# A graph-attention edge softmax on one core: scores summed on TensorE, both directions' carries in one round, the end head by head

**Profiler page.** The page is one execution under the profiler, slowest core; times in us unless marked ns, Lnnn a source line. Parts: engine busy times, 40 slices in busy tenths (PEclk is TensorE's granted clock), DMA queues, the critical chain, the costliest instruction groups (busy, mean ns, idle before and its releaser), DMA issues. The chain is left out here.

```text
span 2100.0 us, 34778 instructions
## 1 busy us (share of the span) xinstructions
PE 1684.1 (80%) x8737; PEld 1358.6 (65%) x8738; DVE 1252.8 (60%) x3174; ACT 873.9 (42%) x2435; POOL 957.7 (46%) x1061
## 2 busy tenths in 40 slices
PE   1803996998997991699989989998999682529996
PEld 0602775886776771488777777886777461528886
DVE  4685443554444558566666765666677664736775
ACT  1420563663664650133333323332333376515552
POOL 0205777777777500366645554775555000231112
PEclk9956997998998995699999999999999796559998
DMA  3073112111111100222232236226222530374420
GB/s 81 10 157 94 24 31 57 28 27 25 30 29 21 27 20 0 73 77 85 83 103 72 72 98 188 82 82 144 72 75 72 108 77 24 87 183 142 150 84 23
DMA packets 150896, 153.23 MB, mean 73 GB/s; under 512 B 72421, under 2 KB 124066, under 8 KB 150838
## 3 DMA queue, kind: packets, MB, share of 16 engines
q1 hardware_dynamic: 107396, 84.00, 15.1%
q0 software_dynamic: 41760, 67.94, 13.0%
q10 hardware_dynamic: 1684, 0.65, 0.1%
HBM read 123.35 MB, written 32.44 MB: 74 GB/s over the span
## 5 line engine op out<-in xcount | busy, mean ns | idle before, releaser
L832 POOL DMA_INDIRECT GACC<-sj_dram,idxT x416 | 413.1, 993 | 136.3 <-issue 136.3
L1194 DVE TENSOR_TENSOR GACC<-bank,GACC 125x265 f32 x416 | 179.6, 432 | 224.2 <-PE bank L936 150.8
L843 POOL DMA_INDIRECT G1B<-ft_dram,sidxB x208 | 218.2, 1049 | 88.4 <-issue 47.2
L843 POOL DMA_INDIRECT G0B<-ft_dram,sidxB x208 | 208.0, 1000 | 94.1 <-issue 53.2
L936 PE MATMUL bank<-RSB,PD 128*125 128x265 f32 x832 | 232.7, 398 | 13.4 <-DVE GACC L1194 13.2
L936 PEld LDWEIGHTS bank<-RSB,PD 128*125 128x125 f32 x832 | 149.6, 188 | 70.3 <-DVE GACC L1194 41.2
L1074 ACT ACTIVATE WqTB<-bank 125x256 f32<-125x256 f32 x200 | 74.8, 379 | 236.1 <-PE bank L944 236.1
L1074 ACT ACTIVATE WqTA<-bank 125x256 f32<-125x256 f32 x200 | 74.9, 380 | 141.4 <-PE bank L944 138.5
L1208 DVE TENSOR_REDUCE GACC<-bank 128x96 f32 (+1 forms) x104 | 26.8, 257 | 166.9 <-PE bank L929 166.9
L1084 ACT ACTIVATE WqTB<-bank,nsqB 125x256 f32<-125x256 f32 x200 | 83.9, 470 | 95.7 <-PE bank L944 95.7
L1954 POOL DMA_INDIRECT out_dram<-O,ids x32 | 34.4, 1074 | 187.5 <-DVEq L2114 180.2
(11 more groups left out here) (535 smaller groups left out, 4769.1 us busy)
## 6 DMA issues: line engine op xcount, KB each, us to landing
RBA<-rel_dram SPq DMA_DIRECT2D x104, 125.0 KB
buf_dram<-ZB SPq DMA_DIRECT2D x32, 257.0 KB, 7.5
W1e<-in_L_ffn_w_dram SPq DMA_DIRECT2D x8, 1024.0 KB, 7.1
W2e<-in_L_ffn_w_dram SPq DMA_DIRECT2D x8, 1024.0 KB, 10.7
GACC<-sj_dram,idxT POOLq DMA_INDIRECT x416
BR<-buf_dram POOLq DMA_DIRECT2D x8, 516.0 KB, 7.0
BE<-buf_dram SPq DMA_DIRECT2D x8, 512.0 KB, 4.3
G0B<-ft_dram,sidxB POOLq DMA_INDIRECT x208
```

The lines of the kernel that those rows point to most:

```text
L832: pool.indirect_dma_start(out=SJ[:, u, :], out_offset=None, in_=sj_dram, in_offset=bass.IndirectOffsetOnAxis(ap=idxT[:, u:u + 1], axis=0)) ...
L843: pool.indirect_dma_start(out=G[par][:, k, :], out_offset=None, in_=ft_dram, in_offset=bass.IndirectOffsetOnAxis(ap=sidx[:, par, k:k + 1], ...
L1194: v.tensor_tensor(acc, bank[6 + k % 2][0:R, 0:265], acc, ALU.add).then_inc(o_used, 1)
```

**Starting point.**

| | before |
|---|---|
| median of 3 runs | 2103.62 us (2103.33 to 2105.26) |
| the profiled execution | 2101.7 us, span 2100.0 us |
| mean granted TensorE clock | 0.893 |
| PE busy | 1684.1 us (80%) |
| DVE busy | 1252.8 us (60%) |
| ACT busy | 873.9 us (42%) |
| POOL busy | 957.7 us (46%) |

**Task.**

```python
s_i = jnp.einsum('hnd,hd->nh', logx, att[:, :DH])
s_j = jnp.einsum('hnd,hd->nh', logx, att[:, DH:])
alpha = jax.nn.leaky_relu(s_i[dst] + s_j[src], 0.2)      # edges and self loops
m = jax.ops.segment_max(alpha, dst, num_segments=n)
a = jnp.exp(alpha - m[dst])
ssum = jax.ops.segment_sum(a, dst, num_segments=n)
a = a / jnp.clip(ssum[dst], MIN_NORM)
out = jax.ops.segment_sum(xj * a[:, :, None], dst, num_segments=n)
```

**Patch.** In the softmax block TensorE sums source score, target score and padding penalty in PSUM by matmuls against the identity, and likewise the self loop's score. ScalarE writes a fifth of each score and VectorE takes the larger of the two, so the leaky ReLU comes ahead of the maximum. The ends of both scans go through TensorE in one round. Instead of scanning again with the carries put in, VectorE adds each row's carry to two precomputed masks (HEAD, TAILS) and takes the maximum with the result of the first scans, in 32 operations on 128x128 elements. The subtraction, the exponential, the turning back and the write of AT go head by head; ScalarE writes part of AT, and the self-loop flag is multiplied in as VectorE writes its part. The first weights and the bias columns of the second mixer block are loaded in the softmax block, into buffers that are held across both.

```diff
+        def load_weights(sp, WS, LAST, WoS, g):
+            head_cols = lambda w_: w_.rearrange("(o p) h k -> p o (h k)", p=P)[:, :, PW * g:PW * (g + 1)]
+            last_row = lambda w_: bass.AP(w_.tensor, (D - 1) * 2 * D * PAIRS + PW * g, [[0, P], [1, PW]])
+            sp.dma_start(WS["k"][:], head_cols(Wk)).then_inc(wk_in, 16)
+            sp.dma_start(LAST["k"][:], last_row(Wk)).then_inc(wk_in, 16)
+            sp.dma_start(WS["q"][:], head_cols(Wq)).then_inc(wq_in, 16)
+            sp.dma_start(LAST["q"][:], last_row(Wq)).then_inc(wq_in, 16)
+            for k, b_, loaded in (("k", bk, wk_in), ("q", bq, wq_in)):
+                sp.wait_ge(loaded, 48 * g + 32)
+                sp.dma_start(WS[k][P - 1:P, DT - 1, :], b_.rearrange("h k -> (h k)")[PW * g:PW * (g + 1)].rearrange("(a k) -> a k", a=1)).then_inc(loaded, 16)
+            sp.dma_start(WoS[:], Wo.rearrange("h k d -> (h k) d").rearrange("(c p) d -> p c d", p=P)[:, 4 * g:4 * g + 4, :]).then_inc(wp_in, 16)
...
-                S0, S1 = (mk("S0", [P, DT, PW]), mk("S1", [P, DT, PW])) if first else (early[:, k].rearrange("p (o k) -> p o k", o=DT) for k in range(2))
+                S0, S1 = (mk("S0", [P, DT, PW]), mk("S1", [P, DT, PW])) if first else (S0B, S1B)
...
-                WoS = mk("WoS", [P, 4, D])
+                WoS = mk("WoS", [P, 4, D]) if first else WoSB
...
+                        load_weights(sp, WS, LAST, WoS, g)
+                    if first:
+                        weights(g0)
...
+        held = ExitStack()
+        S0B, S1B = (early[:, k].rearrange("p (o k) -> p o k", o=DT) for k in range(2))
+        LASTB = {k: sb(f"last{k}B", [P, PW], ctx=held) for k in "kq"}
+        WoSB = sb("WoSB", [P, 4, D], ctx=held)
+        bcB = sb("bcB", [P, 16], ctx=held)
...
+            @block.sync
+            def _(sp):
+                with nc.allow_non_contiguous_dma("bias columns"):
+                    sp.dma_start(bcB[:], bv.rearrange("h k -> (h k)").rearrange("(c p) -> p c", p=P)).then_inc(c_in, 16)
+                load_weights(sp, {"k": S0B, "q": S1B}, LASTB, WoSB, 2)
             @block.tensor
             def _(pe):
-                def turn(banks, source):
-                    for h in range(GH):
-                        for b in range(SB):
-                            last = pe.transpose(bank[banks + h][:, b * P:(b + 1) * P], source(b, h), ident[:])
+                def score(to, terms):
+                    for b in range(SB):
+                        out_b = to[:, b * P:(b + 1) * P]
+                        for n_, t_ in enumerate(terms):
+                            left, right = (t_(b), ident[:]) if n_ < 2 else (ident[:], t_(b))
+                            last = pe.matmul(out_b, left, right, start=(n_ == 0), stop=(n_ == len(terms) - 1))
                     last.then_inc(tr, 1)
-                turn(0, lambda b, h: SJ[:, b * P:(b + 1) * P, h])
-                turn(4, lambda b, h: SD[:, b * P:(b + 1) * P, h])
-                pe.wait_ge(ev_v, 1)
-                turn(0, lambda b, h: SD[:, b * P:(b + 1) * P, GH + h])
-                n = 2
-                for k in range(2):
-                    pe.wait_ge(ev_v, n + 1)
-                    if k == 0:
-                        pe.wait_ge(ev_a, 1)
-                    for b in range(SB):
-                        pe.transpose(bank[4][0:GH, b * P:(b + 1) * P], TL[:, b, :], ident[:])
-                        last = pe.transpose(bank[5][0:GH, b * P:(b + 1) * P], ALB[:, b, :], ident[:])
-                    last.then_inc(tr, 1)
-                    pe.wait_ge(ev_v, n + 2)
-                    for b in range(SB):
-                        last = pe.transpose(bank[6][:, b * GH:(b + 1) * GH], CR[:, k + b * P:k + (b + 1) * P], ident[0:GH, 0:GH])
-                    last.then_inc(tr, 1)
-                    n += 2
+                source = lambda h: lambda b: SJ[:, b * P:(b + 1) * P, h]
+                target = lambda k: lambda b: SD[:, b * P:(b + 1) * P, k]
                 def back(bank_, source):
                     for b in range(SB):
                         w = min(P, STEPS - b * P)
                         last = pe.transpose(bank[bank_][:, b * P:b * P + w], source(b)[0:w], ident[0:w, 0:w])
-                    return last
-                pe.wait_ge(ex_done, 1)
+                    last.then_inc(tr, 1)
                 for h in range(GH):
-                    back(h, lambda b: XS[:, h, b * P:(b + 1) * P]).then_inc(tr, 1)
-                pe.wait_ge(ev_v, n + 1)
+                    score(bank[h], (source(h), target(h), lambda b: PEN[:, b, :]))
+                pe.wait_ge(ev_v, 2)
+                for b in range(SB):
+                    last = pe.transpose(bank[4][0:GH, b * P:(b + 1) * P], ALB[:, b, :], ident[:])
+                last.then_inc(tr, 1)
+                back(5, lambda b: FI[:, b * P:(b + 1) * P])
+                for h in range(2):
+                    score(bank[6 + h], (target(h), target(GH + h)))
+                pe.wait_ge(ev_v, 3)
+                for b in range(SB):
+                    pe.transpose(bank[0][0:GH, b * P:(b + 1) * P], TLF[:, b, :], ident[:])
+                    last = pe.transpose(bank[1][0:GH, b * P:(b + 1) * P], TLB[:, b, :], ident[:])
+                last.then_inc(tr, 1)
+                pe.wait_ge(ev_a, 6)
+                for h in range(2, GH):
+                    score(bank[2 + h], (target(h), target(GH + h)))
+                pe.wait_ge(ev_v, 4)
+                for k, carried in enumerate((CRF, CRB)):
+                    for b in range(SB):
+                        last = pe.transpose(bank[2][:, (k * SB + b) * GH:(k * SB + b + 1) * GH], carried[:, k + b * P:k + (b + 1) * P], ident[0:GH, 0:GH])
+                last.then_inc(tr, 1)
                 for h in range(GH):
-                    back(4 + h, lambda b: SS[:, h, b * P:(b + 1) * P]).then_inc(tr, 1)
-                pe.wait_ge(ev_v, n + 2)
-                back(0, lambda b: FI[:, b * P:(b + 1) * P]).then_inc(tr, 1)
+                    pe.wait_ge(ex_done, 2 * h + 1)
+                    back(h, lambda b: XS[:, h, b * P:(b + 1) * P])
+                    pe.wait_ge(ex_done, 2 * h + 2)
+                    back(4 + h, lambda b: SS[:, h, b * P:(b + 1) * P])
             @block.scalar
             def _(act):
-                act.wait_ge(tr, 2)
+                def fifth(buf, h, from_):
+                    act.activation(buf[:, h, :], from_[:], ACT.Copy, scale=0.2).then_inc(ev_a, 1)
                 for h in range(GH):
-                    last = act.activation(SI[:, h, :], bank[4 + h][:], ACT.Copy)
-                last.then_inc(ev_a, 1)
-                act.wait_ge(ex_in, 1)
-                act.activation(XS[:], XS[:], ACT.Exp).then_inc(ex_done, 1)
-                act.activation(SS[:], SS[:], ACT.Exp).then_inc(ex_done, 1)
+                    act.wait_ge(tr, h + 1)
+                    fifth(XS, h, bank[h])
+                act.wait_ge(tr, 5)
+                act.activation(AR[:], bank[4][0:GH, :], ACT.Copy).then_inc(ev_a, 1)
+                act.wait_ge(tr, 6)
+                act.activation(AT[:, :, 2 * GH], bank[5][:, 0:STEPS], ACT.Copy).then_inc(ev_a, 1)
+                for h in range(GH):
+                    act.wait_ge(tr, (7, 8, 10, 11)[h])
+                    fifth(SS, h, bank[(6, 7, 4, 5)[h]])
+                for h in range(GH):
+                    act.wait_ge(ex_in, 2 * h + 1)
+                    act.activation(XS[:, h, :], XS[:, h, :], ACT.Exp).then_inc(ex_done, 1)
+                    act.wait_ge(ex_in, 2 * h + 2)
+                    act.activation(SS[:, h, :], SS[:, h, :], ACT.Exp).then_inc(ex_done, 1)
+                    act.wait_ge(tr, 13 + 2 * h)
+                    act.activation(AT[:, :, h], bank[h][:, 0:STEPS], ACT.Copy).then_inc(ev_a, 1)
             @block.vector
             def _(v):
                 c = dve_steps.on(v)
-                c(v.tensor_copy(D0L[:, 0:SB * P], d0))
-                c(v.memset(D0L[:, 0:SB * P].rearrange("p (b e) -> p b e", b=SB)[:, :, 0:1], -BIG))
-                v.memset(D0L[:, SB * P:], -BIG)
+                def ends(buf, e):
+                    return buf[:].rearrange("p h (b e) -> p h b e", b=SB)[:, :, :, e]
+                def leaky(buf, h, from_, count):
+                    v.wait_ge(ev_a, count)
+                    return v.tensor_tensor(buf[:, h, :], from_, buf[:, h, :], ALU.max)
+                bh = lambda ap: ap.rearrange("p h b -> p b h")
                 v.tensor_reduce(AL[:], D0, AX.X, ALU.min)
                 c(v.tensor_scalar(FI[:], d0, -1.0, None, ALU.is_lt))
-                c(v.tensor_copy(ALB[:], AL[:].unsqueeze(2).to_broadcast([P, SB, GH])))
-                v.wait_ge(tr, 1)
+                v.tensor_copy(ALB[:], AL[:].unsqueeze(2).to_broadcast([P, SB, GH])).then_inc(ev_v, 2)
+                c(v.tensor_copy(D0L[:, 0:SB * P], d0))
+                v.memset(D0L[:, 0:SB * P].rearrange("p (b e) -> p b e", b=SB)[:, :, 0:1], -BIG)
+                c(v.memset(D0L[:, SB * P:], -BIG))
```

(113 more changed lines are left out.)

**After the run.** The edit saved 0.89% of the run time.

The changed kernel takes 2082.70 us (median of 4; 2080.19 to 2085.39), the kernel before 2103.68 us (median of 4). The ratio is 0.9911, with a 95% interval of 0.9889 to 0.9933: 19 to 21 us faster, where 36 us were forecast, and outside the range of 2060 to 2076 us.

The account below looks back on a forecast made before the run. VectorE was taken to bound the softmax block: its chain sums to 45 us instead of 74, 29 us less. The second mixer block's start gives 7 us less: in all 36 us less, 2067.5 us, range 2060 to 2076.

Parts of the forecast that it names:

- one transpose or matmul in about 0.2 us: Softmax block, until the first head's scores are summed and a fifth written: TensorE's price per operation, giving 3 us.
- VectorE as the limit throughout: Softmax block: VectorE, busy 58.0 of 71 us against TensorE's 18.2, sets the length; every microsecond off its chain shortens the kernel.
- until VectorE works on the first head: Start of the softmax block: the first head's scores are summed and a fifth of them written in 3 us.
- four heads and the copies of the ends: Softmax block: per head one operation at 0.62 us and two scans at 1.14 us, 12.6 us with the copies.
- HEAD and TAILS: Softmax block, making the two masks: eight scans of a quarter's length on VectorE, 2.8 us.
- carries: Softmax block: one round of two copies and two scans on 4 partitions, 4.6 us.
- self-loop scores: Softmax block: VectorE's work on the self loops' scores, 2.5 us.
- 32 small operations, with the carries' copy: Softmax block: 32 small VectorE operations at about 0.22 us each, 7 us.
- maximum and subtractions: Softmax block: maximum and two subtractions, three passes of 2.2 us, 7.5 us with the waits between heads.
- what is exposed at the end: End of the softmax block: last head's exponentials, turning and write of AT, 4.5 us where 13.1 us stood before.
- the early loads: Start of the second mixer block: weights loaded ahead leave VectorE's four preparing operations, 2.3 us of 9.5: 7 us less.
- a lower granted clock through the second mixer block: Second mixer block: the clock recovers later and stays lower, 5% of nearly 800 us, about 2108 us; slower given 0.02.

**Why the forecast had the direction right and twice the size.**

**The main cause: TensorE became the limit of the block, for its strided weight loads.** The block shrank from 74.1 to 60.3 us, 14 us instead of the 29 forecast. TensorE sums each head's scores by full-precision matmuls against the identity. They read their left operand from the buffer at every 4th or 8th element, 16 or 32 bytes apart, and a weight load (the load of that operand) of that kind took 0.23 us at the full clock, against 0.11 to 0.12 us for one of contiguous columns. With the operands taken from contiguous columns and nothing else changed (the scores are then in the wrong places), the same 216 matmul records took 31.9 us of TensorE instead of 46.1, the block 49.8 us and the kernel 2073.1 us instead of 2082.7. At half the clock four such strided loads took 0.94 us (782.20 to 783.14) against 0.93 us at the full one, while a contiguous load went from 0.11 to 0.21 us: the pace of the strided ones does not follow TensorE's clock. The Trainium skill, Advanced Engine Details and Errata, section SBUF Cachelines, says that accesses which each hit another 16-byte line pay a penalty; the matmul loads here agree, at twice the time. The transposes don't: with the same strides they took 0.13 us each at the full clock (8 in 1.17 us, of which the last is 0.27 us), and why they are spared no run shows. The trace before has only transposes on these columns, so its row gives no hint of the price of the matmuls:

```profile
789.12 2.05 PE L1300 MATMUL bank<-ident,GACC 128*128 128x128 f32 x16 [0.56 <-DVE XS L1359]
```

**The step that failed first: "one transpose or matmul in about 0.2 us", and with it VectorE as the limit throughout.** The forecast set 3 us until the first head was ready, then let VectorE set the pace with about 3 us a head, and priced no wait behind. At 0.2 us the 12 matmuls of a head would take 2.4 us and hold nobody up. Measured were 0.39 us for a matmul at the full clock (4.65 us for 12): it is two loads and two multiplications in the trace, so a head is 24 records, 16 of them strided. The first head, for the most part at half the clock, took 5.5 us (780.90 to 786.38). The trace before shows the doubling to whoever counts. This row of its timeline (kernel before, second mixer block) is of a loop with 8 matmuls in the code; in the row above 16 transposes stand as x16 too:

```profile
870.27 4.65 PE L885 MATMUL bank<-projT,WkTB 128*128 128x256 f32 x16
```

| piece of VectorE's chain, us | forecast | measured | with contiguous operands |
|---|---|---|---|
| until VectorE works on the first head | 3 | 6.2 | 5.7 |
| four heads and the copies of the ends | 12.6 | 17.5 | 13.3 |
| HEAD and TAILS | 2.8 | 2.6 | 2.6 |
| wait for the turned ends of the scans | 0 | 2.8 | 0 |
| carries | 4.6 | 3.6 | 3.6 |
| self-loop scores | 2.5 | 5.4 | 2.5 |
| 32 small operations, with the carries' copy | 7 | 8.9 | 8.9 |
| maximum and subtractions | 7.5 | 7.7 | 7.7 |
| what is exposed at the end | 4.5 | 5.6 | 5.6 |
| sum | 45 | 60 | 50 |

The first two rows, the wait and the self loops hold 13.8 us more than was forecast, and contiguous operands gave 10.4 us of it back. The largest part of what they leave, 2.7 us until the first head, fits the count of records at half the clock: 24 at 0.21 us are 5.1 us, where 12 at 0.2 us are 2.4 us. This is an estimate; no run has fewer records. The small operations took 0.27 us each and not 0.22, which cost 1.9 us with the copy. The other rows were right in sum only: 1.1 us too little for the exposed end and 0.2 us for the maximum, against 1.0 us too much for the carries and 0.2 us for HEAD and TAILS.

**The price of the sums on TensorE.** With the scores turned by transposes and added on VectorE as before, and all else as in the changed kernel, the block took 55.1 us. Summing on TensorE thus made this block 5.2 us longer, and the gain of 14 us came from the other parts together; no run takes them apart. This rests on the lengths in one profiled execution of each kernel; two kernels whose blocks do the same work differ by 0.2 us (60.3 and 60.1) and 0.5 us (49.8 and 49.4). It is the layout that decides the sign: with contiguous operands the block is 5.3 us shorter than with the sums on VectorE. What it would cost to write the scores so that each head's lie in contiguous columns, no run shows.

**The second cause: the early loads gave 1.5 us instead of 7, for they uncovered another wait.** The forecast read the 9.5 us between VectorE's first operation in the second mixer block and TensorE's first as a wait for weights. GpSimd clears a large buffer there at the same moment, for 5.6 us and then 0.5 us, and VectorE's copy of 128x4 elements stood for 5.88 us until both were done. Before the change the same copy stood for 3.01 us and ended at 863.02 us with the second clearing (863.00):

```profile
856.91 5.62 POOL L823 MEMSET GACC<- 128x6625 f32 x1 [134.65 <-POOLq L1276]
...
860.01 3.01 DVE L1119 COPY bcpB<-bcB 128x4 f32<-128x4 f32 x1 [2.90 <-DMA bcB<-in_L_mix_bv_dram]
862.47 0.53 POOL L824 MEMSET ZB<- 128x514 f32 x1
```

Behind the wait of 2.90 us for the bias columns this was easy to miss, but the same copy later in that kernel took 0.16 us. With the loads early, the copy began under the clearing and stood for all of it. With the large clearing moved into the softmax block the copy took 0.32 us and TensorE began after 2.5 us, where the forecast had 2.3. The Trainium skill, SBUF — State Buffer, section Who interferes with whom, says that GpSimd and a VectorE operation in a 2-port mode, which copies can enter, exclude one another, and the later one waits in full. The trace agrees: 5.88 us beside the clearings against 0.32 us without the large one. It also says that a VectorE operation with two SBUF inputs is not held up by a GpSimd one that only writes, and here too the trace agrees: 16 operations on mask and maximum took 4.29 us beside the clearing and 4.29 us without it.

**Together the two causes are most of the gap, not all of it.** With contiguous operands and the clearing moved, the block took 49.4 us and the start of the next 2.5 us: 31.8 us less than before in these two stretches, where 36 were forecast and the change as it is gave 15.3. What the block keeps above the forecast, 4.9 us (49.4 against the forecast's sum of 44.5), is for the most part the first head (2.3 us) and the small operations (1.9 us). The whole kernel took 2063.5 us against 2101.7 before on the same chip, ratio 0.9824: 37 us less (0.0176 x 2101.7), the size that was forecast. That match is luck in part: in the profiled execution the code ahead of the block, which did not change, ended 4.2 us earlier than in the kernel before, and the code behind the first transposes was 3.4 us shorter. The cause of these differences is open.

**The clock did not eat the gain.** The forecast named a lower granted clock through the second mixer block as the way to a slower kernel. The clock was at its full level (2.4 GHz) from 786 to 818 us, while TensorE summed, and over 174 us from about the start of that block's loop it was 0.97 of full on average, against 0.98 before; the time from the first transposes to the kernel's end was even 1.9 us shorter. Busy time by engine and PEclk (third number from the end), first before, then after:

```profile
886.00:1060.00 174.00, 168.60 (x732) 138.17 (x732) 108.36 (x293) 57.68 (x202) 107.25 (x130) 0.98 0.27 79
```

```profile
872.00:1046.00 174.00, 168.26 (x728) 138.19 (x727) 106.92 (x288) 57.99 (x204) 106.17 (x129) 0.97 0.28 81
```

**What to carry to other kernels.**

Before work moves to an engine that looks idle, price it there in records of the same kind: count how many records one call makes, and look at the step of the operand, as a transpose of strided columns (0.13 us here) says nothing about a matmul on them (0.47 us here, by two loads at 0.23). An engine at 18 of 71 us became the limit once the new work took it to 46 of 60 us, for its order puts work that is not yet needed ahead of what the others wait for. When a wait for loads is removed, look at every operation between block start and first use for a duration that its size does not explain, and at what GpSimd does at that moment.

**What the runs showed of the hardware.**

- A full-precision weight load of 128 columns took 0.11 to 0.12 us from contiguous columns and 0.23 us from every 4th or 8th element at the full clock; at half the clock 0.21 and 0.24 us. Transposes of the same strided columns took 0.13 us at the full clock.
- A VectorE copy of 128x4 elements stood for 5.88 us while GpSimd cleared 128x6625 and then 128x514 elements, and took 0.16 us with no clearing beside it; a 128x1 operation issued 0.04 us after the start of the clearing took its usual 0.15 us.
- Small operations on 128x128 elements with a scalar per partition and two operands in SBUF took 0.27 us each in a row (16 in 4.29 us), nearly twice a quarter of a 512-column operation of the same kind (4 in 2.50 us).
